# Up corrections of the low-rank experts in half columns over two sets of four banks

## The edit

The up corrections are made in half columns (256 of 512): four experts by two rounds by two halves. The first half of both rounds uses banks up_ps and wi_ps, the second half the four low_ps banks; round 1 takes the other 256 columns of the banks of round 0 and waits for their copies. ScalarE copies tiles 0 and 2 of each set, VectorE 1 and 3. The up factors come in four transfers in place of two, and the second down factors are issued behind wi and the first rows of x. The down corrections are made in two plain rounds, the first after the copies of the first halves, the second after those of the second halves. Row 0 is merged in two halves, and its `up` starts on the first. TensorE's last warm-up matmuls are shortened, and TensorE waits for fewer semaphores: from row 13 on VectorE waits for the relu instead, and `down` leaves out waits that an earlier one covers.

```diff
-WARM_UP = (512,) * 6 + (256,)
+WARM_UP = (512,) * 5 + (384,)
 FIRST = 2
 EARLY = 16
+SLOT_SEEN = 13
 LOADED_AHEAD = 4
 PE_LOADED_AHEAD, PE_LOADED_FIRST = 12, 2
 COPY_BEHIND = (1, 3, 5, 7)
...
+        def half_bank(r, h, i):
+            return (up_ps + [wi_ps], low_ps)[h][i][:, r * HALF:(r + 1) * HALF]
+        def halves_made(r, h, i):
+            return (r * 2 + h) * TILES + i + 1
...
             for r in range(ROUNDS):
-                sp.dma_start(upf_sb[:, r, :], up_factors[r, :, :]).then_inc(upf_in[r], 16)
-            for r in range(ROUNDS):
-                sp.dma_start(downf_sb[:, r, :], down_factors[r, :, :]).then_inc(downf_in[r], 16)
+                sp.dma_start(upf_sb[:, r, 0:D + HALF], up_first[r, :, :]).then_inc(upf_in[r][0], 16)
+                sp.dma_start(upf_sb[:, r, D + HALF:D + F], up_second[r, :, :]).then_inc(upf_in[r][1], 16)
+            sp.dma_start(downf_sb[:, 0, :], down_factors[0, :, :]).then_inc(downf_in[0], 16)
             sp.dma_start(wi_sb[:, :], wi_t).then_inc(wi_in, 16)
             sp.dma_start(xt_sb[:, 0:FIRST, :], xt_0).then_inc(xt_in[0], 16)
+            sp.dma_start(downf_sb[:, 1, :], down_factors[1, :, :]).then_inc(downf_in[1], 16)
             sp.dma_start(wo_sb[:, :, :], wo_t).then_inc(wo_in, 16)
             sp.dma_start(xt_sb[:, FIRST:EARLY, :], xt_1).then_inc(xt_in[1], 16)
             sp.dma_start(xt_sb[:, EARLY:B, :], xt_2).then_inc(xt_in[2], 16)
...
-            pool.wait_ge(row_w1_made, FROM_PSUM)
+            pool.wait_ge(row_w1_made, FROM_PSUM + 1)
...
-            for e in (0, 2, 4, 6):
-                act.wait_ge(w1_product, e + 1)
-                act.activation(w1[:, e, :], table_bank(e)[:, :], ACT.Copy).then_inc(w1_by_act, 1)
-            act.wait_ge(w1_by_dve, 3)
-            act.activation(w1[:, 7, HALF:F], table_bank(7)[:, HALF:F], ACT.Copy).then_inc(w1_by_act, 1)
+            for r in range(ROUNDS):
+                for h in range(2):
+                    for i in (0, 2):
+                        act.wait_ge(w1_product, halves_made(r, h, i))
+                        act.activation(w1[:, r * TILES + i, h * HALF:(h + 1) * HALF], half_bank(r, h, i),
+                                       ACT.Copy).then_inc(w1_copied[r][h], 1)
 
             def copy_w2(e):
-                act.wait_ge(w2_product[e], 1)
+                act.wait_ge(w2_product[e // TILES], e % TILES + 1)
                 act.activation(w2_raw[:, e, :], table_bank(e)[:, :], ACT.Copy, scale=ALPHA).then_inc(w2_copied, 1)
 
...
             def make_row_w1(j):
                 if j == FROM_PSUM:
                     dve.wait_ge(wi_copied, 1)
-                if j >= SLOTS:
+                if j >= SLOT_SEEN:
+                    dve.wait_ge(hidden_made, j - SLOTS + 1)
+                elif j >= SLOTS:
                     dve.wait_ge(up_product, j - SLOTS + 1)
-                dve.scalar_tensor_tensor(
-                    out=row_w1[:, j % SLOTS, :], in0=w1[:, bass.ds(experts[j], 1), :].rearrange("p e f -> p (e f)"),
-                    scalar=ALPHA, in1=wi_sb[:, :] if j < FROM_PSUM else wi_ps[:, :], op0=ALU.mult, op1=ALU.add).then_inc(row_w1_made, 1)
+                for cols in (slice(0, HALF), slice(HALF, F)) if j == 0 else (slice(0, F),):
+                    dve.scalar_tensor_tensor(
+                        out=row_w1[:, j % SLOTS, cols],
+                        in0=w1[:, bass.ds(experts[j], 1), cols].rearrange("p e f -> p (e f)"), scalar=ALPHA,
+                        in1=wi_sb[:, cols] if j < FROM_PSUM else wi_ps[:, :], op0=ALU.mult, op1=ALU.add)\
+                        .then_inc(row_w1_made, 1)
...
-            copy_w1(1)
-            copy_w1(3)
-            copy_w1(7, HALF)
-            copy_w1(5)
+            for r in range(ROUNDS):
+                for h in range(2):
+                    for i in (1, 3):
+                        dve.wait_ge(w1_product, halves_made(r, h, i))
+                        dve.tensor_copy(w1[:, r * TILES + i, h * HALF:(h + 1) * HALF], half_bank(r, h, i))\
+                            .then_inc(w1_copied[r][h], 1)
             dve.wait_ge(wi_in, 16)
-            dve.wait_ge(w1_by_dve, 4)
-            dve.wait_ge(w1_by_act, 5)
+            dve.wait_ge(w1_copied[1][1], TILES)
...
             for r in range(ROUNDS):
-                pe.wait_ge(upf_in[r], 16)
-                for i in range(TILES):
-                    tile = slice(i * TILE_ROWS, (i + 1) * TILE_ROWS)
-                    pe.matmul(table_bank(r * TILES + i)[:, :], upf_sb[tile, r, 0:D], upf_sb[tile, r, D:D + F],
-                              start=True, stop=True).then_inc(w1_product, 1)
-            def w2_products(*experts_and_chunks):
-                for e, c in experts_and_chunks:
-                    r, i = divmod(e, TILES)
-                    tile = slice(i * TILE_ROWS, (i + 1) * TILE_ROWS)
-                    product = pe.matmul(table_bank(e)[:, c * D:(c + 1) * D], downf_sb[tile, r, c * 128:(c + 1) * 128],
-                                        downf_sb[tile, r, F:F + D], start=True, stop=True)
-                    if c == CH - 1:
-                        product.then_inc(w2_product[e], 1)
+                for h in range(2):
+                    pe.wait_ge(upf_in[r][h], 16)
+                    if r == 1:
+                        pe.wait_ge(w1_copied[0][h], TILES)
+                    for i in range(TILES):
+                        tile = slice(i * TILE_ROWS, (i + 1) * TILE_ROWS)
+                        pe.matmul(half_bank(r, h, i), upf_sb[tile, r, 0:D],
+                                  upf_sb[tile, r, D + h * HALF:D + (h + 1) * HALF], start=True, stop=True)\
+                            .then_inc(w1_product, 1)
+            def w2_products(r):
+                pe.wait_ge(downf_in[r], 16)
+                pe.wait_ge(w1_copied[1][r], TILES)
+                for c in range(CH):
+                    for i in range(TILES):
+                        tile = slice(i * TILE_ROWS, (i + 1) * TILE_ROWS)
+                        product = pe.matmul(table_bank(r * TILES + i)[:, c * D:(c + 1) * D],
+                                            downf_sb[tile, r, c * 128:(c + 1) * 128], downf_sb[tile, r, F:F + D],
+                                            start=True, stop=True)
+                        if c == CH - 1:
+                            product.then_inc(w2_product[r], 1)
 
             def up(j):
-                pe.wait_ge(row_w1_made, j + 1)
+                pe.wait_ge(row_w1_made, j + 2 if j else 1)
                 if j < SLOTS:
                     pe.wait_ge(w2_copied, COPIES_BEFORE_UP[j])
-                else:
+                elif j < SLOT_SEEN:
                     pe.wait_ge(hidden_made, j - SLOTS + 1)
                 for c in range(CH):
+                    if j == 0 and c == CH // 2:
+                        pe.wait_ge(row_w1_made, 2)
                     product = pe.matmul(up_ps[j % SLOTS][:, c * S:(c + 1) * S],
                                         row_w1[:, j % SLOTS, c * 128:(c + 1) * 128], xt_sb[:, j, :],
                                         start=True, stop=True)
                 product.then_inc(up_product, 1)
 
-            def down(j, into):
-                pe.wait_ge(hidden_made, j + 1)
+            def down(j, into, hidden_seen):
+                if j + 1 > hidden_seen:
+                    pe.wait_ge(hidden_made, j + 1)
...
-            pe.wait_ge(downf_in[0], 16)
-            pe.wait_ge(w1_by_act, 1)
-            pe.wait_ge(w1_by_dve, 1)
-            w2_products((0, 0), (1, 0))
-            pe.wait_ge(w1_by_act, 2)
-            w2_products((0, 1), (1, 1), (2, 0))
-            pe.wait_ge(w1_by_dve, 2)
-            w2_products((0, 2), (1, 2), (2, 1), (3, 0))
-            w2_products((0, 3), (1, 3), (2, 2), (3, 1))
-            pe.wait_ge(downf_in[1], 16)
-            pe.wait_ge(w1_by_act, 3)
-            w2_products((4, 0), (2, 3), (3, 2))
-            pe.wait_ge(w1_by_act, 4)
-            w2_products((4, 1), (6, 0), (3, 3))
-            w2_products((4, 2), (6, 1))
-            pe.wait_ge(w1_by_dve, 4)
-            pe.wait_ge(w1_by_act, 5)
-            w2_products((4, 3), (6, 2), (5, 0), (7, 0))
-            w2_products((6, 3), (5, 1), (7, 1))
-            w2_products((5, 2), (7, 2))
-            w2_products((5, 3), (7, 3))
+            w2_products(0)
+            w2_products(1)
...
                 if n == 0:
                     pe.wait_ge(w2_merged, E)
-                if n >= TILES:
-                    pe.wait_ge(out_made, n - TILES + 1)
-                down(2 * n, low_ps[n % TILES][:, 0:D])
+                seen = EARLY + n - SLOTS + 1
+                down(2 * n, low_ps[n % TILES][:, 0:D], seen)
                 if n < OUT_PAIRS - 1:
-                    down(2 * n + 1, low_ps[n % TILES][:, D:2 * D])
-            down(B - 1, up_ps[0][:, 0:D])
+                    down(2 * n + 1, low_ps[n % TILES][:, D:2 * D], seen)
+            down(B - 1, up_ps[0][:, 0:D], seen)
 
```

(15 more changed lines are left out.)

## The computation

```python
# B, S, D, F = 32, 128, 128, 512; rank 16 + 16; 8 experts; ALPHA = 2; all float32
h  = einsum('bsd,fd->bsf', x, wi)
h += ALPHA * einsum('bsr,fr->bsf', einsum('bsd,rd->bsr', x, common_wi_a), common_wi_b)
h += ALPHA * (x[b] @ experts_wi_a[id[b]].T) @ experts_wi_b[id[b]].T     # per row b
h  = relu(h)
y  = einsum('bsf,df->bsd', h, wo)
y += ALPHA * einsum('bsr,dr->bsd', einsum('bsf,rf->bsr', h, common_wo_a), common_wo_b)
y += ALPHA * (h[b] @ experts_wo_a[id[b]].T) @ experts_wo_b[id[b]].T
return x + y
```

## Baseline

| what | value |
|---|---|
| time, median of 3 runs (lowest, highest) | 71.77 us (71.17, 71.94) |
| time of the profiled execution | 71.29 us |
| its span in the profile | 69.3 us |
| TensorE matmul busy | 66.2 us, 95% |
| VectorE, ScalarE, GpSimd busy | 30.0, 26.7, 10.1 us |
| granted clock of TensorE | 1.00 of full speed in every slice |
| DMA engines from 1.73 to 16 us | 91% busy or more in every stretch, 285 GB/s rising to 430 GB/s |

### One profiled run, no edit

The page is one execution under the profiler, slowest core; times in us unless marked ns, Lnnn a source line. Parts: engine busy times, 40 slices in busy tenths (PEclk is TensorE's granted clock), DMA queues, the critical chain, the costliest instruction groups (busy, mean ns, idle before and its releaser), DMA issues.

```text
span 69.3 us, 1784 instructions
## 1 busy us (share of the span) xinstructions
PE 66.2 (95%) x599; PEld 62.0 (89%) x599; DVE 30.0 (43%) x53; ACT 26.7 (39%) x47; POOL 10.1 (15%) x12
## 2 busy tenths in 40 slices
PE   5999999999999999999999999999999999999960
PEld 2243999999999999999999999999999999999950
DVE  0006898776877735054053252351450450520230
ACT  2406998888866650230330330320311302303300
POOL 1000007999990000000000000000000000000000
PEclk9999999999999999999999999999999999999999
DMA  0999999999100000220220201202202202202111
GB/s 0 284 304 341 428 434 421 430 425 383 43 0 0 0 9 0 76 76 0 82 74 5 76 24 52 80 5 76 76 0 76 80 5 76 77 4 76 56 57 38
DMA packets 4041, 8.23 MB, mean 119 GB/s; under 512 B 450, under 2 KB 2754, under 8 KB 3650
## 3 DMA queue, kind: packets, MB, share of 16 engines
q1 hardware_dynamic: 4032, 8.13, 31.5%
q10 hardware_dynamic: 2, 0.00, 0.0%
HBM read 6.03 MB, written 2.10 MB: 117 GB/s over the span
## 4 chain that ended last, share of the span: by engine, by line
PE 95%; DVE 0%; issue 0%
PE up_ps L245 41%; PE low_ps L253 40%; PE low_ps L213 4%; PE up_ps L225 3%; PE low_ps L233 2%; PE up_ps L233 2%; PE up_ps L253 2%; PE low_ps L225 1%; DVE out_sb L203 0%; PE wi_ps L233 0%; PE wi_ps L225 0%
## 5 line engine op out<-in xcount | busy, mean ns | idle before, releaser
L136 ACT ACTIVATE hidden<-up_ps 128x512 f32<-128x512 f32 x32 | 19.2, 599 | 34.4 <-PE up_ps L245 34.4
L245 PE MATMUL up_ps<-xt_sb,row_w 128*128 128x128 f32 x256 | 31.3, 275 | 0.0
L253 PE MATMUL low_ps<-w,hidden 128*128 x248 | 30.3, 275 | 0.0
L245 PEld LDWEIGHTS up_ps<-xt_sb,row_w 128*128 128x128 f32 x256 | 29.9, 192 | 0.1
L253 PEld LDWEIGHTS low_ps<-w,hidden 128*128 128x128 f32 x248 | 29.0, 192 | 0.0
L165 DVE SCALAR_TENSOR_TENSOR row_w<-w,wi_ps 128x512 f32<-128x512 f32 x29 | 19.8, 683 | 3.2 <-PE up_ps L245 2.9
L175 DVE TENSOR_TENSOR out_sb<-low_ps,x_sb 128x256 f32<-128x256 f32 x15 | 6.4, 425 | 25.8 <-PE low_ps L253 25.8
L116 POOL TENSOR_TENSOR w<-w_raw,wo_sb 128x512 f32<-128x512 f32 x8 | 9.9, 1284 | 10.3 <-ACT w_raw L132 10.3
L213 PE MATMUL low_ps<-const-bfloat16-1.0 128*128 128x512 bf16 (+1 forms) x7 | 2.9, 594 | 0.8 <-PEq L335 0.8
L158 DVE COPY w<-up_ps 128x512 f32<-128x512 f32 x1 | 0.7, 692 | 5.9 <-PE wi_ps L225 5.9
L213 PEld LDWEIGHTS low_ps<-const-bfloat16-1.0 128*128 128x128 bf16 x7 | 0.9, 135 | 2.1 <-issue 2.1
(11 more groups left out here) (20 smaller groups left out, 13.5 us busy)
## 6 DMA issues: line engine op xcount, KB each, us to landing
x_sb<-x SPq DMA_DIRECT2D x2, 1024.0 KB, 12.6
out<-out_sb SPq DMA_DIRECT2D x15, 128.0 KB, 1.7
xt_sb<-xt SPq DMA_DIRECT2D x1, 1024.0 KB, 8.9
xt_sb<-xt SPq DMA_DIRECT2D x1, 896.0 KB, 6.9
upf_sb<-up_factors SPq DMA_DIRECT2D x2, 320.0 KB, 3.1
downf_sb<-down_factors SPq DMA_DIRECT2D x2, 320.0 KB, 4.7
wi_sb<-wi_t SPq DMA_DIRECT2D x1, 256.0 KB, 5.2
wo_sb<-wo_t SPq DMA_DIRECT2D x1, 256.0 KB, 5.2
```

What stands on the lines that cost most here:

```text
L136: act.activation(hidden[:, j, :, :].rearrange("p c t -> p (c t)"), up_ps[j % SLOTS][:, :], ACT.Relu).then_inc(hidden_made, 1)
L245: product = pe.matmul(up_ps[j % SLOTS][:, c * S:(c + 1) * S], row_w1[:, j % SLOTS, c * 128:(c + 1) * 128], xt_sb[:, j, :], start=True, sto ...
L253: product = pe.matmul(into, hidden[:, j, c, :], w2[:, bass.ds(experts[j], 1), c, :].rearrange("p e d -> p (e d)"), start=(c == 0), stop=(c ...
```

## Timing with the edit

Run time went up by 1.7%.

| | before | after |
|---|---|---|
| time, median of 22 runs each | 71.37 us | 72.66 us |
| lowest, highest | 70.68, 72.62 us | 71.61, 75.38 us |
| profiled execution, its span | 71.29, 69.3 us | 72.63, 70.7 us |

The ratio after to before is 1.017, 95% interval 1.0139 to 1.0201: the change makes the kernel 1.7% slower, about 1.2 us. Medians here are over all runs of a kernel, and ratios leave out disturbed executions, which run longer whatever the kernel, so a median can stand further from the kernel before than its ratio says.

The account below looks back on a forecast made before the run. The prediction held TensorE to be the bound from the first up product on, with gain possible only at the start, capped by x's landing: 71.77 - 0.3 + 0.15 = 71.6 us, range 71.0 to 72.2.

Parts of the forecast that it names:

- the DMA engines are full from 1.7 us on: Load queue at the start: bytes ahead of x rows 2 to 15 stay the same, so only 0.3 of 0.7 us reaches the end.
- the overhead of shorter packets: Load queue ahead of x: two more transfers with shorter packets take back 0 to 0.5 us, likeliest 0.15.
- the first up product at 8.7 us, 0.7 earlier: Start of the kernel: by TensorE alone, half-column copies and merging row 0 in halves bring this product forward from 9.44 us.
- the merge of row 0: Before the first up product: half columns leave about 0.5 us here, and merging in halves takes off another 0.3 us.
- the dropped waits: From the first up product on: TensorE never rests, so these are hidden already and give nothing.
- x for row 2 caps any gain: Start of row 2: x lands at 10.9 us, TensorE wants it at 11.2, so the slack is only 0.3 us.
- The rival named in the prediction: Ahead of row 2: shorter packets delay x by 0.8 us, TensorE idles, 72.3 us; slower by over 1% given 0.09.

## Review

### Why the prediction was wrong

**The main cause.** The time went from 71.37 to 72.66 us mainly because the up factors come in four transfers in place of two, and these stand at the head of the load queue. That split alone, put into the old kernel, cost 1.5% (72.13 against 71.19 us, ratio 1.0152, 1.0102 to 1.0203); the whole change cost 1.7%. Seen from the other end it is less clear: with two transfers again in the changed kernel 1.0% of loss was left (71.99 us, ratio 1.0101, 0.9997 to 1.0205). SyncE needs about 0.47 us from one issue to the next, so everything behind is issued 0.94 us later. Rows 2 to 15 of x landed at 10.9 us in the old kernel and at 12.3 in the changed one. Over all profiles they landed at 11.8, 12.1 and 12.3 us where SyncE issued the factors in four transfers by columns, and at 10.9, 10.9, 11.0 and 11.8 where they came in two: 0.9 us later on average. Which late load stops TensorE differs: with the split alone in the old kernel it was the first down factors (landed at 7.52 us, TensorE idle 0.91 us for them), in the changed kernel the second down factors.

**The step that failed: "the DMA engines are full from 1.7 us on", so two more transfers cost only the overhead of shorter packets, 0 to 0.5 us, 0.15 in the likeliest case.** The later issue alone is 0.94 us, which the forecast counted as nothing, and x landed 1.4 us later (12.3 against 10.9) between the two profiles. A busy share near one was taken as a backlog that hides the issues. The traces speak against such a backlog early on: in the changed kernel the share fell to 0.87, 0.85 and 0.87 in the stretches from 1.7 to 7.1 us, and the time from issue to landing of this load did not shrink by what it was issued later (6.9 us in the old kernel; 7.1, 6.9 and 6.6 in the three others with four up transfers from SyncE and another order or split; 7.3 in the changed one). What of the 1.4 us goes beyond the 0.94 is within what this load varies by: with the old queue and the new work of the engines it took 7.83 us once and 7.0 another time. A split into halves by partitions, with rows as long as before, was slower still (ratio 1.028, x issued at 5.77 and landed at 12.39), so the loss needs no short rows. Whether short rows add to it is not shown. Moving two of the transfers to ScalarE's queue did not bring x forward either (12.3 us, one profile), and why is open.

**The step that was left out: the down factors.** The prediction counted only x as a load that could stop TensorE. The diff also puts the second down factors two places back. They were issued at 4.01 us (before 2.1), landed at 9.56, and TensorE idled 1.08 us for them; the first up product came at 10.71 in place of 9.44. But this wait is not a second loss on top: with these factors put back into their old place the first up product started at 9.33 us, TensorE then stood ahead of row 2 until 11.86, and the kernel took 72.51 us, as slow as before that repair.

**The gain that was not there: the first up product at 8.7 us, 0.7 earlier.** Copying does begin 1.13 us earlier, but the end of it hardly moves (the merge that follows it begins at 8.25 us, before at 8.46), as each set of copies waits for products that wait for the copies of the set before, and 16 half copies cost more than 8 whole ones (on ScalarE two halves take 0.66 us and two whole ones 1.08). And the prediction took the merge of row 0 for what releases the first up product. In the old kernel that merge was done at 8.46 + 0.69 = 9.15 us, and it was TensorE itself that was not free before 9.5: its chain of waits runs through the down corrections (L233).

```profile
6.79 0.69 PE up_ps L233 x9
...
8.46 1.04 PE low_ps L233 x24
```

These down corrections start at 6.73 us and fill TensorE's time between the copies. In two plain rounds, with the old load queue and the old warm-up, they start at 7.65 and run as one block up to the first up product at 9.65. That kernel took 71.77 us against 71.19, ratio 1.0088 (1.0049 to 1.0126): a small loss in place of a gain. Where it arises is not settled. In its profile 0.21 us stand ahead of the first up product and 0.13 in the records up to row 16 (15.51 us in place of 15.38). In the profile with the shorter warm-up the first up product came at 9.42, as early as in the old kernel, but x landed at 11.84 and TensorE stopped for it.

**What held.** From the first up product on the pitch of the records did not change, so the dropped waits gave nothing. That x for row 2 caps any gain was borne out: it was the next load to stop TensorE once the down factors were back in place. The rival named in the prediction, x 0.8 us late and 72.3 us, came nearest, but it laid the delay on shorter packets and the stop ahead of row 2; in the changed kernel the stop was at the second down factors. The forecast also started 0.4 us too high, from a median of three runs (71.77) where 22 gave 71.37, so its number lies closer to the measured 72.66 than its reasoning does: it meant 0.2% less, and 1.7% more was measured. The costs do not add: the split alone 1.5% and the engines' work alone 0.9% come to 1.7% together. A later TensorE would wait less for the same load; no run tests that this is the reason.

### What to carry to other kernels

At the head of a kernel count the issues in a queue as you count its bytes: each transfer put in front shifts everything behind it by its issue time (0.47 us here), and the loads that suffer are those with the least slack (here the down factors, and x with 0.3 us), not the one that was split. Look at such a landing in more than one profile: the same load in the same queue landed at 11.0 and at 11.84 us. To see what releases an engine follow its chain of waits, and not only the last input that it needs. When one late load is mended, look for the next that stands level with it before giving the gain a number. And halving pieces so that a consumer starts sooner moves the start; the end moves only if the chain of copies and products behind it gets shorter too, and if the work that used to fill its gaps still can.

### What the runs showed of the hardware

Four transfers over 64 partitions took longer to issue than the two of twice the rows that they replaced: 0.55 to 0.60 us each against 0.38 to 0.43. That the number of partitions is the reason is not shown, as the next transfer, over 128 partitions, took 0.59 us too.

The profile's granted clock did not show a slow TensorE. In the profile of the changed kernel with only the up factors back in two transfers (a run of 72.97 us), TensorE's down corrections followed each other 0.21 us apart:

```profile
8.49 0.46 PE L258 MATMUL up_ps<-downf_sb 32*128 32x128 f32 x3
...
8.71 0.46 PE L258 MATMUL up_ps<-downf_sb 32*128 32x128 f32 x3
```

The same rows stood 0.11 us apart in the kernel with the old queue and the old warm-up:

```profile
7.84 0.31 PE L258 MATMUL up_ps<-downf_sb 32*128 32x128 f32 x3
...
7.95 0.31 PE L258 MATMUL up_ps<-downf_sb 32*128 32x128 f32 x3
```

The granted clock reads 1.00 in both stretches. The factor of two is that between the two levels of the clock, 1.2 and 2.4 GHz; that it was the clock is inferred from this factor alone. The slow corrections are why the first up product came at 10.9 us in that profile, so its start says nothing of the loads.
